# New orders for all engines of an attention-and-experts kernel, with own banks for image 1

## The diff under test

The lists of calls of GpSimd, ScalarE, VectorE and TensorE get new orders, and the third transfer of x is issued ahead of the weights. Image 1 has its turned pixels in bank 3 and its attention output in bank 0; the other images have them the other way round. The two halves of an image's turned probabilities are copied by a call that names the half, on ScalarE or VectorE, and a semaphore for each image counts them, in place of one semaphore for each half. Warm-up matmuls are distributed anew (8 at the start as before; 10 later in place of 15). The waits of `attend`, `turn_x1`, `turn_x2`, `turn_b2` and of the first blocks of the experts follow the new banks and counts.

```diff
         banks = ctx.enter_context(nc.psum_tensor("banks", [P, 8, 512], F32))
-        ps_x1 = banks[:, 0, 0:P]
+        ps_x1 = [banks[:, 3 if i == 1 else 0, 0:P] for i in range(IMAGES)]
         ps_q = [banks[0:C, 1 + k, 0:P] for k in range(2)]
         ps_k = [banks[C:P, 1 + k, 0:PIX] for k in range(2)]
         ps_qk = [banks[:, 1 + k, 0:PIX] for k in range(2)]
         ps_V = [banks[:, 1 + k, 0:P] for k in range(2)]
         ps_S = [banks[:, 4 + PT * k:4 + PT * k + PT, 0:PIX] for k in range(2)]
         ps_PT = [banks[:, 4 + PT * k:4 + PT * k + PT, 0:PIX] for k in range(2)]
-        ps_O = banks[:, 3, 0:P].rearrange("p (t c) -> p t c", t=PT)
+        ps_O = [banks[:, 0 if i == 1 else 3, 0:P].rearrange("p (t c) -> p t c", t=PT) for i in range(IMAGES)]
         ps_x2 = banks[:, 0, 0:P]
...
         PT_ps = sem("PT_ps")
-        PT_even = sem("PT_even")
-        PT_odd = sem("PT_odd")
+        PT_kept = [sem(f"PT_kept{i}") for i in range(IMAGES)]
         O_ps = sem("O_ps")
...
             sp.dma_start(X[:, PT:TILES, :], x[:, PT:TILES, :]).then_inc(x_in[1], 16)
+            sp.dma_start(X[:, TILES:2 * TILES, :], x[:, TILES:2 * TILES, :]).then_inc(x_in[2], 16)
             sp.wait_ge(w_clear, 1)
             for k in range(PT):
                 rows = slice(C * k, C * k + C)
                 sp.dma_start(WQK[rows, 0, DB * k:DB * k + DB], attn_w[rows, A_WQ:A_WQ + DB]).then_inc(wqk_in, 16)
-            sp.dma_start(X[:, TILES:2 * TILES, :], x[:, TILES:2 * TILES, :]).then_inc(x_in[2], 16)
             for k in range(PT):
...
             last.then_inc(iota_ready, 1)
-            add_bias(0)
             first_pow(2)
             first_pow(3)
+            add_bias(0)
             add_bias(1)
...
             second_pow(3)
-            for e in range(0, 8):
+            stretch(1, 0)
+            stretch(1, 1)
+            add_up(1)
+            stretch(1, 2)
+            add_up(2)
+            stretch(1, 3)
+            stretch(1, 4)
+            add_up(3)
+            for e in range(5, 8):
                 stretch(1, e)
-            add_up(1)
-            add_up(2)
-            add_up(3)
             add_up(5)
...
                 act.wait_ge(x1_ps, i + 1)
-                nc.scalar.copy(X1T[i // IMG][:, i % IMG, :], ps_x1).then_inc(X1T_ready, 1)
+                nc.scalar.copy(X1T[i // IMG][:, i % IMG, :], ps_x1[i]).then_inc(X1T_ready, 1)
             def queries(i):
...
                 last.then_inc(prob_ready, 1)
-            def probs(i):
+            def probs(i, m):
                 act.wait_ge(PT_ps, i + 1)
-                nc.scalar.copy(PTS[i // IMG][:, i % IMG, 0, :], ps_PT[i % 2][:, 0, :]).then_inc(PT_even, 1)
+                nc.scalar.copy(PTS[i // IMG][:, i % IMG, m, :], ps_PT[i % 2][:, m, :]).then_inc(PT_kept[i], 1)
             def stretch_first(i):
...
             turn_x1(0)
+            turn_x1(1)
             queries(0)
-            turn_x1(1)
             queries(1)
-            exps(0)
+            turn_x1(2)
             values(0)
             values(1)
+            exps(0)
+            turn_x1(3)
             exps(1)
-            probs(0)
-            turn_x1(2)
-            probs(1)
+            probs(0, 0)
+            probs(1, 1)
             queries(2)
-            turn_x1(3)
+            probs(1, 0)
             queries(3)
+            exps(2)
             values(2)
+            exps(3)
+            values(3)
+            probs(2, 1)
+            probs(2, 0)
             stretch_first(0)
             turn_x2(0)
-            exps(2)
             stretch_first(1)
             turn_x2(1)
-            values(3)
-            exps(3)
-            probs(2)
             gelu_table()
-            tanh(0)
-            probs(3)
             for g in range(0, 4):
                 gelu(g)
+            tanh(0)
+            for g in range(4, 7):
+                gelu(g)
+            turn_x2(2)
+            gelu(7)
             turn_gates(0)
-            gelu(4)
-            gelu(5)
-            turn_x2(2)
-            gelu(6)
-            gelu(7)
+            gelu(8)
+            gelu(9)
             turn_x2(3)
-            for g in range(8, 11):
-                gelu(g)
+            gelu(10)
+            gelu(11)
             tanh(1)
-            for g in range(11, 15):
+            for g in range(12, 24):
                 gelu(g)
             turn_gates(1)
-            for g in range(15, 32):
+            for g in range(24, 32):
                 gelu(g)
...
                     .then_inc(nmax_ready, 1)
-            def probs(i):
+            def probs(i, m):
                 dve.wait_ge(PT_ps, i + 1)
-                nc.vector.tensor_copy(PTS[i // IMG][:, i % IMG, 1, :], ps_PT[i % 2][:, 1, :]).then_inc(PT_odd, 1)
+                nc.vector.tensor_copy(PTS[i // IMG][:, i % IMG, m, :], ps_PT[i % 2][:, m, :]).then_inc(PT_kept[i], 1)
             def invert_sums(i):
...
                 for t in range(PT):
-                    last = nc.vector.scalar_tensor_tensor(out=T[h][:, n + t, :], in0=ps_O[:, t, :],
+                    last = nc.vector.scalar_tensor_tensor(out=T[h][:, n + t, :], in0=ps_O[i][:, t, :],
                                                           scalar=rsum[h][:, n + t:n + t + 1],
...
             first_moments(0)
+            first_variance(0)
             first_stats(1)
-            first_variance(0)
             first_moments(1)
             first_variance(1)
+            first_stats(2)
             first_norm(0)
-            first_stats(2)
+            first_norm(1)
             first_moments(2)
-            first_norm(1)
+            first_stats(3)
             first_variance(2)
-            first_stats(3)
             first_moments(3)
+            first_variance(3)
             keys(0)
-            first_variance(3)
+            first_norm(2)
+            keys(1)
             peaks(0)
-            keys(1)
-            first_norm(2)
             first_norm(3)
             peaks(1)
+            probs(0, 1)
             invert_sums(0)
-            probs(0)
             invert_sums(1)
-            probs(1)
+            keys(2)
+            keys(3)
             sum_tokens(0)
             second_stats(0)
+            peaks(2)
             second_moments(0)
-            keys(2)
+            peaks(3)
             second_variance(0)
             sum_tokens(1)
             second_stats(1)
             second_moments(1)
+            second_variance(1)
             second_norm(0)
-            second_variance(1)
             turn_b2()
-            keys(3)
-            peaks(2)
+            invert_sums(2)
+            probs(3, 0)
             second_norm(1)
             route(0, 0)
-            peaks(3)
             route(0, 1)
-            invert_sums(2)
-            probs(2)
-            for stage in range(2, 6):
-                route(0, stage)
-            probs(3)
+            sum_tokens(2)
+            second_stats(2)
+            probs(3, 1)
+            second_moments(2)
+            route(0, 2)
+            invert_sums(3)
+            sum_tokens(3)
+            route(0, 3)
+            second_variance(2)
+            route(0, 4)
+            route(0, 5)
+            second_stats(3)
             route(0, 6)
-            invert_sums(3)
+            second_norm(2)
+            route(0, 8)
             route(0, 7)
-            route(0, 8)
-            sum_tokens(2)
             route(0, 9)
-            second_stats(2)
+            second_moments(3)
             route(0, 10)
-            second_moments(2)
-            second_variance(2)
-            sum_tokens(3)
-            second_stats(3)
-            second_moments(3)
-            second_norm(2)
             second_variance(3)
-            route(1, 0)
             second_norm(3)
-            for stage in range(1, 7):
+            for stage in range(0, 4):
                 route(1, stage)
+            weigh(0)
+            for stage in range(4, 7):
+                route(1, stage)
+            weigh(1)
+            route(1, 7)
+            weigh(2)
             route(1, 8)
-            route(1, 7)
             route(1, 9)
+            weigh(3)
             route(1, 10)
-            weigh(0)
-            weigh(1)
-            weigh(2)
-            weigh(3)
             weigh(4)
+            finish(0)
             weigh(5)
-            finish(0)
             weigh(6)
...
                 pe.wait_ge(x1_ready, i + 1)
-                if i > 0:
-                    pe.wait_ge(X1T_ready, i)
-                nc.tensor.transpose(ps_x1, X1[i // IMG][:, n:n + PT, :].rearrange("p t c -> p (t c)"),
+                if i > 1:
+                    pe.wait_ge(X1T_ready, 1 if i == 2 else i)
+                nc.tensor.transpose(ps_x1[i], X1[i // IMG][:, n:n + PT, :].rearrange("p t c -> p (t c)"),
                                     ident[:, :]).then_inc(x1_ps, 1)
...
                 if i >= IMG:
-                    pe.wait_ge(PT_even, i - IMG + 1)
-                    pe.wait_ge(PT_odd, i - IMG + 1)
+                    pe.wait_ge(PT_kept[i - IMG], PT)
```

(96 more changed lines are left out.)

## The computation

```python
x = x + attention(_ln_c(x))       # 4 images, 64 channels, 256 pixels; q, k of depth 16
t = _to_tokens(x)                 # (4, 256, 64)
t = t + ffn(_ln_t(t))             # 8 experts, hidden 256, top 2 by softmax of xt @ Wr + br
x = _from_tokens(t, x)

# attention
q = wq.x + bq; k = wk.x + bk; v = wv.x + bv
attn = softmax(q^T k, axis=-1);  out = v attn^T
# ffn: every expert on every token, then the two chosen are summed with their weights
xe = xn * ln_g[e] + ln_b[e]
h = gelu(xe @ W1[e] + b1[e]);  y = h @ W2[e] + b2[e]
out = (weights * y[top_idx]).sum
```

## Where the time went without the edit

| what | value |
|---|---|
| median of 3 runs | 65.9 us (65.78 to 66.23) |
| profiled execution | 65.81 us, its span 64.0 us |
| TensorE matmuls busy | 57.9 us, 90% of the span |
| VectorE busy | 32.4 us, 51% |
| ScalarE busy | 33.3 us, 52% |
| GpSimd busy | 24.6 us, 38% |
| granted TensorE clock | full throughout |

### Its profile

One profiled execution on the slowest core, in us unless ns is written; L12 is line 12 of the kernel. 1 busy time (PEld: TensorE's weight loads), 2 busy tenths in 40 slices (PEclk: granted clock), 3 DMA queues, 4 the chain that ended last, 5 costly groups with the idle time before them and its releaser, 6 DMA issues.

```text
span 64.0 us, 1191 instructions
## 1 busy us (share of the span) xinstructions
PE 57.9 (90%) x356; PEld 33.2 (52%) x356; DVE 32.4 (51%) x152; ACT 33.3 (52%) x78; POOL 24.6 (38%) x48
## 2 busy tenths in 40 slices
PE   1987799799799999999999999999999999999940
PEld 0314356398445677955266285283643718722630
DVE  2367779458997799674007992040402204024730
ACT  5301337823349997709937729539195592930000
POOL 5165690000660895515059916143060003403500
PEclk9999999999999999999999999999999999999999
DMA  0442469720000000000056720006681000011011
GB/s 0 97 96 43 160 112 400 243 88 0 5 0 0 5 10 0 0 0 9 1 157 200 209 105 0 10 9 177 200 219 51 0 0 0 0 41 48 3 41 41
DMA packets 4270, 4.45 MB, mean 70 GB/s; under 512 B 2196, under 2 KB 2840, under 8 KB 4264
## 3 DMA queue, kind: packets, MB, share of 16 engines
q1 hardware_dynamic: 3944, 4.34, 22.9%
q10 hardware_dynamic: 320, 0.03, 0.5%
HBM read 4.08 MB, written 0.29 MB: 68 GB/s over the span
## 4 chain that ended last, share of the span: by engine, by line
PE 67%; DVE 18%; DMA 4%; SPq 3%; issue 3%; ACT 2%
PE banks L856 25%; PE banks L883 23%; PE banks L813 5%; DMA X<-in_x_dram 4%; DVE nmax L509 3%; PE banks L866 3%; PE banks L798 3%; DVE KS L503 2%; DVE X L495 2%; PE banks L835 2%; SPq L245 2%; PE banks L900 2%; ACT PR L378 2%; DVE T L527 2%; DVE X L559 1%
## 5 line engine op out<-in xcount | busy, mean ns | idle before, releaser
L414 ACT ACTIVATE H<-banks,PF 128x512 f32<-128x512 f32 x32 | 19.8, 683 | 9.3 <-PE banks L856 9.3
L856 PE MATMUL banks<-XE,W1F 64*128 64x256 f32 x128 | 16.8, 394 | 0.0
L883 PE MATMUL banks<-H,W2F 128*64 128x512 f32 x64 | 15.3, 603 | 0.0
L856 PEld LDWEIGHTS banks<-XE,W1F 64*128 64x128 f32 x128 | 11.4, 186 | 5.7 <-issue 4.4
L321 POOL TENSOR_TENSOR acc<-acc,gated 128x512 f32<-128x512 f32 (+1 forms) x6 | 6.5, 1088 | 16.5 <-DVE gated L639 16.5
L639 DVE SCALAR_TENSOR_TENSOR gated<-banks,B2T,GS 128x512 f32<-128x512 f32 (+1 forms) x7 | 4.6, 672 | 11.3 <-PE banks L883 11.3
L307 POOL TENSOR_SCALAR XE<-XF,PF,LB 128x256 f32<-128x256 f32 x15 | 8.2, 562 | 5.3 <-ACT XF L395 5.3
L754 PE MATMUL banks<-zeros 128*128 128x512 f16 x23 | 7.6, 450 | 1.3 <-POOL zeros L324 1.3
L291 POOL TENSOR_TENSOR rs<-base,half 128x4 f32<-128x4 f32 x4 | 4.0, 1012 | 9.9 <-DVE base L552 9.9
L883 PEld LDWEIGHTS banks<-H,W2F 128*64 128x64 f32 x64 | 4.0, 136 | 6.9 <-issue 6.7
L813 PEld LDWEIGHTS banks<-V,PTS 128*128 128x128 f32 x32 | 3.9, 191 | 0.9 <-issue 0.9
(11 more groups left out here) (78 smaller groups left out, 64.8 us busy)
## 6 DMA issues: line engine op xcount, KB each, us to landing
GS<-gates_kept SPq DMA_DIRECT2D x16, 128.0 KB, 3.0
W1F<-in_w_dram SPq DMA_DIRECT2D x1, 768.0 KB, 4.5
W2F<-in_w_dram SPq DMA_DIRECT2D x1, 512.0 KB, 5.0
W1F<-in_w_dram SPq DMA_DIRECT2D x1, 256.0 KB, 3.3
out_dram<-res SPq DMA_DIRECT2D x4, 64.0 KB, 1.6
X<-in_x_dram SPq DMA_DIRECT2D x2, 64.0 KB, 2.0
X<-in_x_dram SPq DMA_DIRECT2D x1, 128.0 KB, 2.5
WQK<-in_attn_w_dram ACTq DMA_DIRECT2D x2, 16.0 KB, 2.1
```

The costliest lines, as they stand in the source:

```text
L414: nc.scalar.activation(H[:, r, :].rearrange("p (t n) -> p t n", t=PT), ps_z[g // J % 2][:, :, PIX * j:PIX * j + PIX], ACT.Gelu, bias=PF[:, ...
L856: nc.tensor.matmul(ps_z[q % 2][:, k, PIX * j:PIX * j + PIX], W1F[rows, e, j, :], XE[h][rows, e, :], start=True, stop=True).then_inc(z_read ...
L883: mm = nc.tensor.matmul(ps_y[s % 2][C * k:C * k + C, :], W2F[:, u, :], H[:, (2 * J * s + J * k + j) % RING, :], start=(j == 0), stop=(j == ...
```

## Forecast, written ahead of the run

The prediction took the kernel as bound by TensorE from 19.66 us on, and mostly by VectorE before. From 65.9 it took 1.0 (earlier layer one) and 1.0 (attention), added 0.8 (late gates, weighing): 64.7 us, between 63.2 and 66.6.

## On the chip

The kernel now needs 4.8% less time.

| what | before | after |
|---|---|---|
| median of 4 runs | 65.84 us | 63.44 us |
| runs that are compared | 65.70 to 66.23 us | 62.58, 62.95 us |
| ratio of these runs | | 0.952 [0.944, 0.961] |
| span of the profiled execution | 64.0 us | 60.2 us |
| profiled execution's own time | 65.81 us | 62.58 us |

The kernel is 4.8% faster: about 3.1 us. Two of its four runs (63.93 and 64.28 us) are of a slower kind, over 1.5% above the kernel's fastest, which most of the kernels here show in some executions and which is left out of every comparison but this table's medians.

What follows compares the result with a forecast made beforehand.

Steps and rivals of the forecast that it cites:

- the 0.5 us that it added ahead of the tokens: VectorE's front: image 3's maxima (0.68 us) before half 0's tokens, image 0's scores behind image 1's queries; tokens 0.5 us later.
- Image 3's softmax out of the way: Between half 0's tokens and layer one: both turns of probabilities move ahead, logits behind two blocks; 1.4 us instead of 2.9.
- the 2.1 us by which the start was missed: Start of the first layer-one block, 22.57 us before: predicted about 1.0 us earlier, net.
- The x transfer and the banks: First stage: early x transfer and separate banks only remove waits, counted within the 0.5 us for the tokens.
- the prediction had 0.2 less: Behind layer one's start: 1.0 us less for image 2's attention, 0.8 us more for late gates and weighing.
- One attention block of 1.03 us less behind the start: Image 2's attention, one of two such blocks behind layer one's start, moves ahead of it: another 1.0 us less.
- 0.8 us allowed for late gates and a late first weighing: Half 0's routing: gates' turn may wait 0.5 us, third layer-two block may wait for the first weighed sum; 0.8 us added.
- the counterpart: Late gates and weighing hold layer two 2.5 us, image 3's turned tokens TensorE 1 us: 67.0 us; slower by over 1%: 0.18.

## Review

### Why the prediction was wrong

The forecast was 64.7 us, 1.2 us less than before, with a range from 63.2 to 66.6. The measured runs took 62.58 and 62.95 us: 3.1 us less. The direction and the main path were right; the size was not, mainly for one step: the 0.5 us that it added ahead of the tokens.

**The main cause of the gain is that the first layer-one block starts 3.1 us earlier (19.45 in place of 22.57 us), with TensorE busy without a break from there as it was before.** This has two parts that runs showed apart.

- *Image 3's softmax out of the way.* The prediction said that the time from the normalised tokens of half 0 to layer one would fall from 2.9 to 1.4 us. It fell to 1.16 (18.29 to 19.45). With the maxima, exponentials and turn of image 3 put back there, layer one started at 20.96 us and the kernel took 63.85 and 64.24 us, 0.9 to 1.7 more, with spans 1.6 and 1.8 longer. The mechanism was right. It was the exponentials that TensorE waited for, not the warm-up matmuls (matmuls on zeros): without the four ahead of layer one the kernel of before took 65.92 us in the one run that kept its clock, and 65.8 with them.
- *The tokens 1.4 us earlier.* Here the prediction failed: it said "I estimate tokens 0.5 us later", and they came 1.37 us earlier (18.29 in place of 19.66). It added VectorE's new work (image 3's maxima of 0.68 us) to a list that it took to be full. But from its first statistics to these tokens VectorE had been idle for 3.72 us. With the new order it has 0.31 us more work there and 1.68 us less idle time. 1.05 us of this lies ahead of the first maxima, where VectorE had waited 0.69 us for the scores; the row from which the prediction took the maxima's length shows 0.7 of that wait, and it was not used. The keys of image 1 and normalised pixels now fill it, and the maxima of image 1 started at 9.64 us and not at 10.69. With only the orders up to these maxima and the x transfer changed, and the old banks, the kernel took 64.8 us in place of 65.8. The other 0.60 us of idle time went between these maxima and the tokens; which of the new orders did that was not tried alone. This step accounts for 1.9 of the 2.1 us by which the start was missed.
- *The x transfer and the banks.* The prediction had them remove only waits in the first stage, within its 0.5 us. Alone the transfer gave 0.3 us of span, no difference in time beyond its interval. With the new orders much more hangs on it: put back behind the weights, it cost 2.1 us. VectorE now takes the statistics of image 2 ahead of normalised pixels that TensorE needs, and the first turn came 1.2 us later. The other 0.9 us is open: in the profiled execution TensorE ran its next matmuls at half pace and lost more still, but that pace also showed in a kernel with the early transfer. The banks were not needed for the 1.0 us of the first stage; the banks alone in the changed kernel were not tried.

Behind the start of layer one the sum was nearly right, by terms that were not. Up to the last layer-two block it was 36.97 us and is 36.25, 0.72 less; the prediction had 0.2 less.

- *One attention block of 1.03 us less behind the start*: right. Put behind the first layer-one block again, with warm-up matmuls in its place, it left the start at 19.36 us and made the kernel 1.9 us slower. Beside its own time, the copy of image 3's probabilities then came late, and TensorE waited 1.48 us ahead of the second layer-one block.
- *0.8 us allowed for late gates and a late first weighing*: TensorE waited for 0.16 us, and for a GELU of ScalarE. VectorE had the gates of half 0 by 26.52 us, just before the first layer-two block ended (26.79). The first weighing ended at 34.47 us, and the third layer-two block, which needs it, started only at about 35.1 (half way through the pair that runs from 33.31 to 36.90). So the counterpart, that late gates hold layer two for 2.5 us, did not come.
- *Left out*: the logits of half 0 (0.55 us) moved behind the start and should have been added. Against it, eight layer-two blocks take 14.54 us in the chain where they took 14.85; they now stand in five places and not in seven, and three in a row take 5.35 us where one alone takes 1.87. The attention block that is left takes 0.93 us and not 1.03. The layer-one blocks take 16.0 us in all in both kernels. So the 0.72 us is 1.03 + 0.10 + 0.31 less 0.55 and 0.16, to within 0.01. That the blocks are shorter because they stand together was read from the chain and not tested by a run.

The span fell by 3.8 us and the time by about 3.1: outside its span the profiled execution has 2.4 us where it had 1.8, and the other run of the changed kernel 2.8. What fills that part is open.

### What to carry to other kernels

When a list of calls is reordered, do not add new work to the end of the busy time: look first for the waits in that list, and ask which later call has its inputs ready by then. A filler matmul in the chain of waits is not yet a cost; what it stands in front of may be waiting for another engine, and here the clock fell in three of four runs without them. Once the main engine is busy without a break to the end, the time is its start plus its work and what follows, so a block moved into its earlier waiting time counts in full: here 1.03 us of attention. The Trainium skill, page "Perfetto Trace Analysis", section "Optimization Strategies", says likewise to work on the engines that the idle matmul engine waits for; this case agrees, as ScalarE's exponentials held TensorE for 1.07 us when they were put back.

### What the runs showed of the hardware

TensorE can run at half pace while the column of the granted clock stays at 1.00. With the x transfer put back, three matmuls of 512 columns, behind a wait of 1.43 us and a first turn, took 1.28 us, 427 ns each, and the granted clock of all stretches from 4.5 to 14 us was 1.00. In the changed kernel the wait there was 0.32 us and the same three took 0.65 us, 217 ns each. The Trainium skill, page "TensorE: Matmul & The Clock Gate", section "Wait — 56ns, not 53.3ns?", gives 426.7 and 215.7 ns from one start to the next for 512 columns at the lower and the full clock; the two measured paces agree with that, so durations of a known matmul tell the level where the column does not.

The longer wait is not shown to be what makes the pace half. With only the orders of the first stage changed in the kernel before, the same three took 1.28 us after a wait of 0.18 us. In both of these executions the first eight warm-up matmuls had taken 3.60 us, so the pace had been low before; but with the attention of image 2 moved back they took 3.60 us too, and the next three 0.65. The profiles differ here without a rule that these runs show.

Four warm-up matmuls of 0.87 us in all stood between a full clock and one of 0.50 for more than 2 us: without them the mean granted clock fell to between 0.925 and 0.974 in three of four runs, which took up to 70.9 us. In the profiled one of these it fell after a microsecond in which TensorE was busy for 0.59. With four more warm-ups in place of an attention block, the mean granted clock was 0.96 in two of four runs. In the profiled one TensorE had waited for 1.48 us, until 23.01; the clock was 1.00 until 25 us, fell in the microsecond behind, and was 0.50 from 26 to 28 us.
